# A mixture layer's first loads gathered into its own block, and twenty small loads on another queue

### What does this kernel compute?

```python
def _L0_ffn_ref(x, Wr, br, W1, b1, g1, be1, m1, v1, W2, b2, g2, be2, m2, v2, Wo, bo):
    feat = jnp.mean(x, axis=0)
    w = jax.nn.softmax(feat @ Wr + br, axis=-1)
    h = jnp.einsum('bfd,edh->bfeh', x, W1) + b1
    h = jax.nn.relu(_bn(h, g1, be1, m1, v1))
    h = jnp.einsum('bfeh,ehk->bfek', h, W2) + b2
    h = jax.nn.relu(_bn(h, g2, be2, m2, v2))
    y = jnp.einsum('bfeh,ehd->bfed', h, Wo) + bo
    return jnp.einsum('bfed,fe->bfd', y, w)

# of the third layer: the sums of edge attributes, made beside the mixture
per_node = jax.ops.segment_sum(edge_attr, src, num_segments=n)

# of the fourth layer: its edges, sorted by target beside the mixture
src, dst = (edge_index[0], edge_index[1])

x = x + _L0_ffn_ref(_layernorm(x, axis=-1)[None], ...)[0]
```

### What does the change do?

The three short blocks go away. A new object, GatStream, carries their loads, the clearing and the payload into the mixture's block. SyncE's queue now issues the router's weights and the two biases, then the edges' targets, the slots and the node tiles; it waits until VectorE has made the second half of the payload out of the targets, loads the sources into the same buffer, and then issues the 24 blocks of weights. VectorE clears the sums per node between the two halves of the payload. GpSimd waits for the slots and the payload itself. The 20 small loads of the norm go on ScalarE's queue, under a semaphore of their own, and VectorE waits for them but no longer for the 24 blocks of weights; TensorE waits for those. The buffer for the edge ends halves and lives as long as the mixture.

```diff
--- before.py
+++ after.py
@@ -490,25 +490,38 @@
         self.scatter.column(pool, i, self.attr[:, u, at, :])
 
 
-def gat_payload(nc, st, src_dram, key_dram, payload):
-
-    with ExitStack() as ctx:
-        a = Alloc(nc, ctx, "payload")
-        ends = a.sb("ends", [P, 2, st.cols], I32)
-        loaded = a.sem("loaded")
-        block = ctx.enter_context(nc.Block())
-
-        @block.sync
-        def _(sp):
-            for i, rows in enumerate((src_dram, key_dram)):
-                sp.dma_start(ends[:, i, :], rows.rearrange("(p c) -> p c", p=P)).then_inc(loaded, 16)
-
-        @block.vector
-        def _(v):
-            v.wait_ge(loaded, 32)
-
-            nc.vector.tensor_scalar(payload[:, :, 0], ends[:, 0, :], float(N - 1), None, ALU.min)
-            nc.vector.tensor_scalar(payload[:, :, 1], ends[:, 1, :], P - 1, None, ALU.bitwise_and)
+class GatStream:
+
+
+
+    def __init__(self, nc, a, loads, src_dram, key_dram, payload, cleared):
+        self.nc, self.payload, self.cleared = nc, payload, cleared
+        self.ends = a.sb("ends", [P, GAT.cols], I32)
+        self.src, self.key = (rows.rearrange("(p c) -> p c", p=P) for rows in (src_dram, key_dram))
+        self.loads = list(loads)
+        self.loaded, self.come, self.paid = a.sem("loaded"), a.sem("come"), a.sem("paid")
+
+    def on_sync(self, sp):
+        sp.dma_start(self.ends[:], self.key).then_inc(self.come, 16)
+        for to, from_ in self.loads:
+            sp.dma_start(to, from_).then_inc(self.loaded, 16)
+        sp.wait_ge(self.paid, 1)
+        sp.dma_start(self.ends[:], self.src).then_inc(self.come, 16)
+
+    def on_vector(self, v):
+        v.wait_ge(self.come, 16)
+        self.nc.vector.tensor_scalar(self.payload[:, :, 1], self.ends[:], P - 1, None,
+                                     ALU.bitwise_and).then_inc(self.paid, 1)
+        self.nc.vector.memset(self.cleared[:], 0.0)
+        v.wait_ge(self.come, 32)
+        self.nc.vector.tensor_scalar(self.payload[:, :, 0], self.ends[:], float(N - 1), None,
+                                     ALU.min).then_inc(self.paid, 1)
+        v.wait_ge(self.loaded, 16 * len(self.loads))
+
+    def on_gpsimd(self, pool):
+        pool.wait_ge(self.loaded, 16 * len(self.loads))
+        pool.wait_ge(self.paid, 2)
+
 
 GROUP = 7
 GROUPS = NT // GROUP
@@ -1198,7 +1211,7 @@
             pipelined(v, GROUPS, 1, [(0, attention), (1, output), (0, keep_h)])
 
 
-def mixture(nc, c, x, w, scatter, payload, hi2, per_node, by_src):
+def mixture(nc, c, x, w, scatter, payload, stream, hi2, per_node, by_src):
 
 
     E = EXPERTS
@@ -1221,32 +1234,38 @@
         p_1 = [a.ps(f"p1{i}", [P, 512]) for i in range(3)]
         p_o = [a.ps(f"po{i}", [P, 512]) for i in range(2)]
         beside = AttributeSums(nc, c, Alloc(nc, ctx, "attribute_sums"), hi2, per_node, by_src, norm.banks)
-        loaded, folded, rooted, ready = a.sem("loaded"), a.sem("folded"), a.sem("rooted"), a.sem("ready")
+        loaded, weighted, folded, rooted, ready = (a.sem(n) for n in ("loaded", "weighted", "folded", "rooted", "ready"))
+        loaded_bn = a.sem("loaded_bn")
         routed, gated, exped, shared = a.sem("routed"), a.sem("gated"), a.sem("exped"), a.sem("shared")
         folding, summed = a.sem("folding"), a.sem("summed")
         share_turned, share_copied = a.sem("share_turned"), a.sem("share_copied")
         made, activated, out, added = a.sem("made"), a.sem("activated"), a.sem("out"), a.sem("added")
         loads = [(wr[:], chunked(w["Wr"])), (br[:], w["br"].partition_broadcast(P)), (bo[:], w["bo"])]
-        loads += [(tile[:, e, :, :], chunked(w[n][e])) for n, tile in zip(("W1", "W2", "Wo"), layers) for e in range(E)]
-        loads += [(tile[:, :, k], w[n][:, k * P:k * P + P].rearrange("e p -> p e")) for n, tile in bn.items()
-                  for k in range(KC)]
+        weights = [(tile[:, e, :, :], chunked(w[n][e])) for n, tile in zip(("W1", "W2", "Wo"), layers) for e in range(E)]
+        loads_bn = [(tile[:, :, k], w[n][:, k * P:k * P + P].rearrange("e p -> p e")) for n, tile in bn.items()
+                    for k in range(KC)]
         PER = 2 * 2 * KC * E
         OUT = (E + 1) * GROUP
         block = ctx.enter_context(nc.Block())
 
         @block.gpsimd
         def _(pool):
+            stream.on_gpsimd(pool)
             scatter.all_columns(pool, payload)
 
         @block.sync
         def _(sp):
             for to, from_ in loads:
                 sp.dma_start(to, from_, allow_slow_non_contiguous=True).then_inc(loaded, 16)
+            stream.on_sync(sp)
+            for to, from_ in weights:
+                sp.dma_start(to, from_, allow_slow_non_contiguous=True).then_inc(weighted, 16)
             beside.on_sync(sp)
 
         @block.tensor
         def _(pe):
             pe.wait_ge(loaded, 16 * len(loads))
+            pe.wait_ge(weighted, 16 * len(weights))
 
             def hidden(g, i, weight, moving):
                 for m in range(KC):
@@ -1308,6 +1327,8 @@
 
         @block.scalar
         def _(act):
+            for to, from_ in loads_bn:
+                act.dma_start(to, from_, allow_slow_non_contiguous=True).then_inc(loaded_bn, 16)
             act.wait_ge(folded, 2)
             for i in "12":
                 nc.scalar.activation(bn[f"v{i}"][:], bn[f"v{i}"][:], ACT.Sqrt).then_inc(rooted, 1)
@@ -1341,7 +1362,9 @@
 
         @block.vector
         def _(v):
+            stream.on_vector(v)
             v.wait_ge(loaded, 16 * len(loads))
+            v.wait_ge(loaded_bn, 16 * len(loads_bn))
 
             done = [0]
 
@@ -2538,11 +2561,10 @@
             hi2 = b.sb("hi2", [1, BY_SRC.tiles + 2 * UNROLL], I32)
             slot = b.sb("slot", [P, GAT.cols], I32)
             pay = b.sb("pay", [P, GAT.cols, 2], I32)
-            copy(nc, [(slot, slot3_dram), (hi2, hi2_dram)], "gat_in")
-            clear(nc, [(per_node, 0.0)])
-            gat_payload(nc, GAT, t["L1_ffn_edge_index"][0], t["L1_ffn_edge_index"][1], pay)
+            stream = GatStream(nc, b, [(slot[:], slot3_dram), (hi2[:], hi2_dram)], t["L1_ffn_edge_index"][0],
+                               t["L1_ffn_edge_index"][1], pay, per_node)
             mixture(nc, c, x, weights("L0_ffn_"), Scatter(nc, b, "gat", slot, by_gat, 0, GAT.cols, SCATTER), pay,
-                    hi2, per_node, by_src)
+                    stream, hi2, per_node, by_src)
         with ExitStack() as cctx:
             a = Alloc(nc, cctx, "conv")
             dinv = a.sb("dinv", [P, NT])
```

### Where does the old version spend its time?

One profiled execution on the slowest core, in us unless ns is written; L12 is line 12 of the kernel. 1 busy time (PEld: TensorE's weight loads), 2 busy tenths in 40 slices (PEclk: granted clock), 3 DMA queues, 4 the chain that ended last, 5 costly groups with the idle time before them and its releaser, 6 DMA issues. The chain is left out here.

```text
span 8935.9 us, 165457 instructions
## 1 busy us (share of the span) xinstructions
PE 7032.6 (79%) x43242; PEld 4820.5 (54%) x43242; DVE 5093.9 (57%) x15650; ACT 2372.3 (27%) x7592; POOL 5750.2 (64%) x6579
## 2 busy tenths in 40 slices
PE   7458849999999867599999978887846999997551
PEld 3332248888888745366666633333324665555441
DVE  8226757777777644343344334444445777777776
ACT  0000016666666522122222200000001222223551
POOL 1777777777777567677777205777725777775552
PEclk9786569999999988799999976565557999997555
DMA  1410027777777743200101002333332222222114
GB/s 49 153 50 16 4 66 174 178 175 174 175 175 175 181 115 69 54 22 22 22 21 22 17 26 83 101 102 102 102 37 49 45 47 45 48 46 38 29 29 152
DMA packets 765478, 712.82 MB, mean 80 GB/s; under 512 B 500179, under 2 KB 632025, under 8 KB 764734
## 3 DMA queue, kind: packets, MB, share of 16 engines
q0 software_dynamic: 229760, 393.62, 19.2%
q1 hardware_dynamic: 535358, 314.92, 12.8%
HBM read 509.19 MB, written 141.14 MB: 73 GB/s over the span
## 5 line engine op out<-in xcount | busy, mean ns | idle before, releaser
L822 POOL DMA_INDIRECT sum_conv_ring<-conv_rows,keep_src x880 | 865.6, 984 | 722.3 <-ACTq L1486 441.3
L1927 POOL DMA_INDIRECT edge_rows_ring<-router_rows,gat_source x1072 | 1041.1, 971 | 326.5 <-issue 326.5
L437 POOL DMA_INDIRECT gat_edges_by_dst<-by_gat_pay,by_gat_slot x1024 | 992.1, 969 | 334.4 <-issue 311.9
L1507 PE MATMUL sum_conv_sum<-sum_conv_ring,sum_conv_mine 128*128 128x256 f32 x1760 | 938.9, 651 | 227.2 <-DMA sum_conv_ring<-conv_rows,keep_src 123.0
L822 POOL DMA_INDIRECT attend_kv<-kv_rows,keep_src x880 | 847.9, 964 | 393.0 <-issue 225.4
L437 POOL DMA_INDIRECT edges_by_dst<-by_dst_pay,by_dst_slot x782 | 799.1, 1022 | 238.3 <-issue 238.3
L2079 DVE TENSOR_REDUCE edge_rows_least<-edge_rows_s 128x4 f32<-128x512 f32 x1072 | 735.7, 689 | 375.0 <-PE edge_rows_s L1984 367.9
L952 PE MATMUL attend_v<-attend_kv,attend_probT 128*128 128x65 f32 x7040 | 893.1, 270 | 0.0
L952 PEld LDWEIGHTS attend_v<-attend_kv,attend_probT 128*128 128x128 f32 x7040 | 865.5, 194 | 0.0
L1507 PEld LDWEIGHTS sum_conv_sum<-sum_conv_ring,sum_conv_mine 128*128 128x128 f32 x1760 | 418.8, 292 | 747.3 <-issue 495.2
L1531 DVE TENSOR_TENSOR conv_sums<-conv_sums,sum_conv_sum 128x256 f32 x880 | 369.9, 420 | 495.9 <-PE sum_conv_sum L1507 471.4
(11 more groups left out here) (434 smaller groups left out, 14395.8 us busy)
## 6 DMA issues: line engine op xcount, KB each, us to landing
attend_qs<-attend_qT SPq DMA_DIRECT2D x1760, 32.0 KB
attributes_by_src<-empty_attr_slots SPq DMA_DIRECT2D x56, 487.5 KB, 14.8
attribute_sums_ring<-attributes_by_src SPq DMA_DIRECT2D x105, 260.0 KB
combine_y<-expert_rows SPq DMA_DIRECT2D x7, 3584.0 KB
edge_rows_ring<-router_rows,gat_source POOLq DMA_INDIRECT x1072
edge_rows<-edge_rows_ring SPq DMA_DIRECT2D x134, 128.0 KB
edge_sums_edge<-edge_rows SPq DMA_DIRECT2D x134, 128.0 KB
gat_edges_by_dst<-by_gat_pay,by_gat_slot POOLq DMA_INDIRECT x1024
```

The costliest lines, as they stand in the source:

```text
L437: pool.indirect_dma_start(self.out, bass.IndirectOffsetOnAxis(self.slot_row[:, c:c + 1], 0), rows, None).then_inc(self.landed[k % 2], 16)
L822: pool.indirect_dma_start(ring[:, t % RING, :], None, rows_dram, bass.IndirectOffsetOnAxis(source[:, t:t + 1], 0)).then_inc(gathered[t % R ...
L1507: nc.tensor.matmul(p_sum[u % 4][:, 0:width], mine[:, u, :], ring[:, u, 0:width], start=True, stop=True).then_inc(multiplied, 1)
L1927: pool.indirect_dma_start(ring[:, b % DEEP, k, :], None, table_dram, bass.IndirectOffsetOnAxis(source[:, t:t + 1], 0)).then_inc(arrived[b ...
```

### What were the times without the change?

| what | value |
|---|---|
| time, median of 3 runs | 8935.63 us (8922.1 to 8946.55) |
| the profiled execution | 8937.8 us |
| its span, first to last instruction | 8935.9 us |
| mean granted clock of TensorE | 0.811 of full speed |
| PE busy in the span | 7032.6 us (79%) |
| VectorE (DVE) busy | 5093.9 us (57%) |
| GpSimd (POOL) busy | 5750.2 us (64%) |
| last attribute scatter of the stage ahead begins | 3651.46 us |
| mixture's last product begins | 5141.9 us |

### What happened to the run time?

About level: a run takes 0.26% less time than it did.

| what | before | with the change |
|---|---|---|
| time, median of 16 runs each | 8943.16 us (8922.1 to 8955.88) | 8917.62 us (8908.85 to 8927.51) |
| ratio | | 0.9974, 95% interval 0.9967 to 0.9982 |
| span of the profiled execution | 8935.9 us | 8922.9 us |
| last scatter of the stage ahead begins, to the mixture's first transpose | 69.6 us | 58.0 us |
| edge sums near the end, first to last load issued | 575.8 us | 563.6 us |

The interval stands for 16 to 30 us less. The last three rows are the same span cut in three: 3721.09 - 3651.46 and 3715.70 - 3657.73 for the start, and the rest is what is left of the span. The first two get 12 us shorter each, and only the first is a stretch that the change touches. The rest is 10.8 us longer, so these two single executions differ by 13.0 us only; what that rest is made of comes further down.

What follows compares the result with a forecast made beforehand. Loads were taken to bound the mixture's start; perfect packing would give 14 us, less some 3 us lost leaves 11 us, so 8935.6 - 11 = 8924.6 us. Predicted 8925 us, between 8908 and 8941 us.

Steps and rivals of the forecast that it cites:

- What bounds the start: First small load to TensorE's first transpose: loads bound it, 37.1 us of DMA work in 51.1 us; 11 us saved.
- some 3 us stay lost: Mixture's start: of 14 us from perfect packing, some 3 us lost as weights still wait behind targets, payload's first half, sources.
- The small values end last, and the 10.4 us behind them stand: Last landing to first transpose: folding, marks, statistics wait for the norm's small values, which probably end last; 10.4 us unchanged.
- Another queue makes them no cheaper: Norm's small loads: tiny pieces cost the same on another queue, which can only lay them where engines have room.
- The strongest way to the other side: Mixture's start: small pieces issued first hold back targets, sources and weights; first transpose some 15 us later, time 8951 us.
- The scatter has slack: GpSimd's scatter ends about 4979 us, last output products begin at 5141.9 us: 160 us slack, TensorE's chain ends the stage.
- The loops are unchanged. The sum is 8935.6 - 11.: Whole kernel: loops keep their time, only the start's 11 us is saved, giving 8924.6 us, 0.12% less.

### Why was the prediction right, and where it fell short?

The kernel took 8917.62 us where it took 8943.16 us before, and the main cause lies in two stretches that got about 12 us shorter each. With the gathered block, the loads that the mixture waits for end sooner, and its first transpose comes 58.0 us instead of 69.6 us after the stage ahead issues its last scatter: 11.7 us. And the edge sums, 4.5 ms later and without one changed instruction, take 563.6 us instead of 575.8 us: 12.2 us, because VectorE's loop stands at another place in its program. With four tiny instructions added on VectorE and all else as in the change, the start still took 57.7 us and the edge sums 574.8 us. Together these are 23.9 us, within the 16 to 30 us of the interval. That the whole gain is their sum is not shown: in the two profiled executions the rest of the program took 10.8 us longer with the change.

- **What bounds the start.** Said: loads, at 0.32, 0.94 and 0.80 of the DMA engines' time, so 14 us with perfect packing, of which some 3 us stay lost. Measured: 11.7 us. Right in kind; that the size fits is in part luck. The forecast took these shares for work that stays the same, 37.1 us. With the change they add up to 42.8 us in the 39.5 us from the first issue to the last landing, as packets of two queues overlap and loads of the attribute ring come in between, so the 3 us can't be found again as a term.
- **The small values end last, and the 10.4 us behind them stand.** Right: VectorE waits for them until 3705.44 us, and the transpose comes 10.3 us later.
- **Another queue makes them no cheaper.** Right, and more so than thought: with the small loads moved to ScalarE's queue and nothing else changed, the start took 69.4 us and the kernel 8937.49 us beside 8934.16 us. With those loads put back on SyncE's queue and the block gathered, the start took 60.0 us. So the block won 9.6 us, and the queue won the other 2.1 us. The likely reason is that the gathered block has a stretch of 6.4 us ahead of the weights in which the engines aren't full. With the queue alone the ring's 0.78 MB also moved ahead, beside the small loads, and no run separates that.
- **The strongest way to the other side: the small pieces hold back the targets, on which sources and weights wait.** It did not come. From the targets' issue to VectorE's use of them 4.0 us passed with the small loads beside them, and 3.5 us with the small loads behind the weights.
- **The scatter has slack.** Right: it ends 150 us ahead of the mixture's last products.
- **"The loops are unchanged. The sum is 8935.6 - 11."** This is the step that failed. The loops' instructions are unchanged, but not their place in the engine's program, and one of them ran 2% faster for it. The sum lacked a term of 12.2 us, more than the term it had. The gain came out at 25.5 us by the medians where 11 us were forecast. That the measured 8917.62 us still lies inside 8908 to 8941 us is luck: the range was wide enough for a term that the forecast did not have, and the kernel before took 8943.16 us over 16 runs, not the 8935.6 us that the sum starts from.

What stays open. First, how the place works. VectorE's rounds of four batches in the edge sums, by the instruction behind the loop's branch (the idle time in brackets ended with nothing that the profile shows), before the change, with it, and with it and the four instructions:

```profile
8361.61 0.19 DVE L2349 TENSOR_TENSOR edge_sums_z<-edge_sums_edge,edge_sums_b 128x32 f32<-128x32 f32 x1 [0.25 <-issue]
...
8379.34 0.19 DVE L2349 TENSOR_TENSOR edge_sums_z<-edge_sums_edge,edge_sums_b 128x32 f32<-128x32 f32 x1 [0.26 <-issue]
```

```profile
8358.41 0.19 DVE L2372 TENSOR_TENSOR edge_sums_z<-edge_sums_edge,edge_sums_b 128x32 f32<-128x32 f32 x1 [0.46 <-issue]
...
8375.72 0.19 DVE L2372 TENSOR_TENSOR edge_sums_z<-edge_sums_edge,edge_sums_b 128x32 f32<-128x32 f32 x1 [0.46 <-issue]
```

```profile
8356.87 0.19 DVE L2374 TENSOR_TENSOR edge_sums_z<-edge_sums_edge,edge_sums_b 128x32 f32<-128x32 f32 x1 [0.25 <-issue]
...
8374.56 0.19 DVE L2374 TENSOR_TENSOR edge_sums_z<-edge_sums_edge,edge_sums_b 128x32 f32<-128x32 f32 x1 [0.26 <-issue]
```

A round took 17.73, 17.31 and 17.69 us. The pause at the branch goes with the place (0.26, 0.46, 0.26 us), yet the longer pause stands in the shorter round. The waits in the stage, before and with the change (who waited for whom: us in total, times, longest), show where it is given back:

```profile
ACT edge_sums_part L2325 <- POOL gat_acc L2273: 228.7, 125, 2.4
...
PE edge_sums_b L2294 <- ACT edge_sums_bound L2332: 159.1, 103, 2.0
...
DVE edge_sums_msg L2361 <- ACT edge_sums_msg L2320: 83.0, 95, 1.0
```

```profile
ACT edge_sums_part L2348 <- POOL gat_acc L2296: 218.4, 128, 3.7
...
PE edge_sums_b L2317 <- ACT edge_sums_bound L2355: 117.3, 78, 2.0
...
DVE edge_sums_msg L2384 <- ACT edge_sums_msg L2343: 66.4, 96, 1.7
```

Five engines hand each batch round here, and VectorE waits for ScalarE 16.6 us less. That 0.2 us more at the branch make the engines fall in step more favourably is an argument, not shown. The Trainium skill's page "Runtime: NRT & Kernel Launch", section "Instruction fetch mechanics", says that instructions are fetched ahead in blocks and that a taken branch can stall where its target lies outside them. A pause at the branch whose length goes with the loop's place agrees with that; that the kernel becomes faster by it does not follow from the rule.

Second, the size of the whole. The rest of the program, without the two stretches, took between 8280.3 and 8301.3 us in eight traces. The three with the shorter edge sums have 8289.7 to 8301.3 us, the five others 8280.3 to 8290.5 us, 12.9 us less on average. But 9.2 of these 12.9 us lie ahead of the first changed instruction: the last scatter of the stage ahead begins at 3657.2 to 3659.7 us in the three and at 3646.2 to 3651.9 us in the five. The kernel with four instructions added, which is the same program up to there as the change, is one of the five, with 3647.5 us. So most of the longer rest can't be put down to the shorter VectorE program behind it, and chance is the likelier reading. The times over many runs leave a gap of their own: with the block gathered and the small loads on SyncE's queue the kernel gained 2 to 18 us, where its two stretches sum to 22.1 us; with the mixture held back by 11.35 us and the edge sums short it lay between 12.5 us under the kernel before and 3.6 us over it, where 12.2 us less were to be expected. How much of the edge sums' 12.2 us reaches the end of the kernel stays open.

### What carries over to other kernels?

Ahead of a stage that waits for loads, count the time from the first issue to the last landing against the DMA engines' share in it: short blocks of copies and clears in front of the main block leave the engines idle, and their loads belong into it. A second queue added little here beside weights that already took 0.94 of the engines' time. For a change worth 0.1%, an unchanged loop elsewhere is not a constant: compare the stages one by one between the traces, and before crediting the idea, add a few instructions to the changed engine's program at a point where it idles, and see whether a stage far behind moves. A second trace of the kernel before tells which stages differ by chance and which by program.

### What did the runs show of the hardware that was not expected?

- Four instructions more or fewer on VectorE, 4.5 ms ahead of a loop, changed that loop by 2%: 574.8 to 575.8 us with 32266 to 32272 VectorE instructions executed ahead of it (five traces), 563.3 to 563.6 us with 32262 or 32263 (three traces). ScalarE's 20 instructions more and other numbers of the semaphores changed nothing there (575.0 and 575.3 us).
- Twenty loads of 4 KB in tiny pieces, moved beside the 6.3 MB of weights, lengthened the weights' issue from 14.5 to 17.7 us and won next to nothing at the end: the first transpose came 69.4 us instead of 69.6 us after the last scatter.
- Packets of two queues beside each other took longer each: 54 ns instead of 50 ns for 1 KB, 12 ns instead of 9 ns for 4 bytes, with the engines' shares adding up to 1.19.
